# A gated-scan attention block and a routed expert layer on one core: elementwise work moved between engines, the spread of the expert weights regrouped, new orders

## The chip, the cores and the metric

One core of a Trainium2 chip runs the whole program. The metric is device time in microseconds of that core, the median of several executions. The kernel is written engine by engine: TensorE (PE, PEld for its weight loads), VectorE (DVE), ScalarE (ACT), GpSimd (POOL) and SyncE (SP, which only issues DMAs) each have one queue of instructions in a fixed order, and wait for each other on semaphores.

## The reference, cut to what matters

The input is 8 sequences of 256 tokens with 128 features. Layer norms without scale ("n0" to "n5" in the kernel) stand around both parts.

```python
x = L0_attn_x
x = x + _layernorm(_L0_attn_ref(_layernorm(x), ...))
x = x + _layernorm(_L0_ffn_ref(_layernorm(x), router_w, router_b, expert_weights))

def _L0_attn_ref(x, ...):
    q, k, v, a = x @ Wq, x @ Wk, x @ Wv, x @ Wa      # a is complex, two halves
    a_c = sigmoid(abs(a)) * exp(1j * angle(a))
    g = x @ Wg
    h = scan over the sequence: h[t] = a_c[t] * h[t-1] + k[t] * v[t]
    y = groupnorm_complex(q * h) * gn_scale + gn_bias   # 32 groups of 4 features
    y = ((y * silu(g)) @ Wo).real
    x = layernorm(x + y) * ln1_scale + ln1_bias
    out = x + (gelu(x @ W1 + b1) @ W2 + b2)
    return layernorm(out) * ln2_scale + ln2_bias

def _L0_ffn_ref(tokens, ...):
    logits = tokens @ router_w.T + router_b             # 8 experts
    w = the two largest of softmax(logits), scaled to sum 1
    return sum over the two experts of w * (tokens @ expert_weights[e])
```

## The kernel before, in words

The 2048 tokens are cut into C = 4 chunks of N = 512 columns (two sequences each, `SEQ = 2`); a tile of 128 partitions x 512 columns is the unit of nearly all work. A chunk has TC = 4 token tiles of 128. Features lie on the partitions in the attention part ("xnT", lines 683 to 685), tokens on the partitions in the norms.

The program is a list of steps, "step/chunk", one list for each engine: the strings TENSOR, SCALAR, VECTOR and GPSIMD (lines 28 to 84). Every engine runs its own list from front to back; "@b" in TENSOR names the PSUM bank (of eight) into which the step writes. Before TensorE writes a bank again it waits until the reader of the last content is done (`readers`, line 503, and line 525 on). So the four strings fix the order of all work; nothing else does. Each step waits for its inputs by semaphores.

One chunk goes through these steps. stats0, moments0 (VectorE), scale0 (GpSimd: variance plus epsilon to the power -1/2, lines 411 to 433), normed0 (VectorE, line 848), turn0 (four transposes), xnT (ScalarE copies them out of PSUM). re_a, im_a, k, v, g, q are one matmul of 512 columns each. The gate's magnitude and angle: re_sq, im_sq, re_abs, lnm, mag, log, inverse, decay, angle on ScalarE, mag2 (line 854), den (859), sign_inv (862), tangent (868), sign_mu (871) on VectorE. turns (GpSimd, line 461) scales the angle; sum (line 881) is its running sum; whole (GpSimd, line 466) adds and so rounds to whole turns; frac (886) subtracts. frac_abs, cosine, sine follow on ScalarE. kv, kv_cos (896), kv_sin (900), scan_re, scan_im (905), q_re, q_im (911), y_parts (919), im_sums (923, 926) are VectorE's; y (GpSimd, line 482) adds the two parts of y; norm0, norm1 (743, ScalarE) square. means (TensorE, lines 560 to 569) sums groups; means on VectorE (lines 929 to 939) makes mean and variance; factors (GpSimd, lines 467 to 479) makes scale and offset of the group norm; y_normed (750, ScalarE) applies them; gated (943) multiplies with the gate. attn (lines 575, 576) multiplies with Wo and adds x. squares1 (674), sums1 (819), scale1, normed1 (669), turn1, x1T (764) make the next norm and turn it; hidden0 to 3 (585), gelu0 to 3 (770), mlp0 to 3 (598) with mlpx (591) are the MLP; squares2, sums2, scale2, normed2 its norm. mul2 and add2 (GpSimd, line 448) apply ln2_scale and ln2_bias; stats3, moments3, scale3 and x2 (949) are the outer norm and residual.

The expert part: turn4, x2T, logits, then the routing on VectorE in steps route0 to route15 (lines 963 to 1028: 32 columns and less), with tanh on ScalarE. split (GpSimd, lines 487 to 497) cuts each token weight into PARTS = 3 bfloat16 numbers; turnw (line 633) transposes the 3 x 8 columns; wT copies them to SBUF, 24 rows x 512; spread0 to 7 (line 640) multiply with a 0/1 matrix `pick` and so put the weight of one expert on all 128 partitions, one PSUM bank each. weigh0 to 7 (line 1036) multiply it with the tokens, and expert0 to 7 (line 647: four matmuls of 128 columns) accumulate over the experts in one bank. squares5, sums5, scale5, normed5 (790) and out (GpSimd, line 485) are the last norm and the residual of chunks 0 to 2; chunk 3 has base (GpSimd, line 455) and last_sum (VectorE, line 1044) in their place. SyncE stores a chunk when it is made (lines 363 to 372), the last in two halves.

Constants: `ident` is made by GpSimd before its list (lines 377 to 382); the steps constants and selectors (GpSimd, lines 385 to 410) make `restart`, `groups`, `centre`, `first_e`, `pick` and `ident_b`. center (GpSimd, lines 434 to 441) takes the mean off the rows of Wo and W2; fold and we0, we1 (TensorE and VectorE) treat other weights. warm (line 537) is 30 transposes of `ident` that nothing uses, first in TensorE's list.

## Time and profile before

| what | value |
|---|---|
| median of 3 runs | 174.63 us (172.85 to 174.83) |
| the profiled execution | 174.04 us |
| its span, first to last instruction | 172.3 us |
| mean granted TensorE clock | 0.913 |
| VectorE busy | 141.7 us (82%) |
| TensorE busy | 136.7 us (79%) |
| ScalarE busy | 92.7 us (54%) |
| GpSimd busy | 85.9 us (50%) |

An engine's busy time is the union of its instructions' durations; instructions of one engine overlap by some 0.1 us, so a duration is longer than the step from one start to the next. A wait that an engine spends inside an instruction that has been started counts as busy. Of the 40 digits in a row of the page each is a slice of 4.3 us, in tenths busy.

### The profile page before, as it was taken

The numbers are of one execution on the slowest core, as the hardware profiler recorded it, in microseconds if no ns is written. First come the engines' busy times: TensorE is split into PE (matmuls) and PEld (weight loads), VectorE is DVE, ScalarE is ACT, GpSimd is POOL, SyncE is SP. The second block draws the span as 40 slices with busy tenths as digits, with TensorE's granted clock in tenths as the row PEclk, the third lists the DMA queues.
The fourth block names the chain that finished last, engine by engine and source line by source line (L and its number), as shares of the span: only waits on it lengthen the run. The fifth ranks groups of instructions, "written<-read, shape, count | busy, mean of one in ns | idle before, by whom it ended". The sixth has DMA issues, their size and how long they took to land.

```text
span 172.3 us, 2613 instructions
## 1 busy us (share of the span) xinstructions
PE 136.7 (79%) x749; PEld 95.4 (55%) x749; DVE 141.7 (82%) x421; ACT 92.7 (54%) x182; POOL 85.9 (50%) x147
## 2 busy tenths in 40 slices
PE   6889597805871279989793998997999999999950
PEld 6745243203250243975582586764877868779840
DVE  1798998999988968897897979989999998982432
ACT  2069597998498739883966536536141111440140
POOL 1699935012706560168667775492455441852242
PEclk9999789975599656999999699999999999999997
DMA  5690000000000000000000000000000000022004
GB/s 154 186 270 18 2 0 0 4 0 0 2 0 0 0 2 0 0 6 0 0 0 0 0 4 0 0 2 2 4 0 0 0 6 0 0 61 65 0 3 119
DMA packets 7295, 3.91 MB, mean 23 GB/s; under 512 B 481, under 2 KB 7154, under 8 KB 7282
## 3 DMA queue, kind: packets, MB, share of 16 engines
q1 hardware_dynamic: 7282, 3.75, 7.5%
q8 instruction: 6, 0.10, 0.3%
q14 instruction: 7, 0.06, 0.1%
HBM read 2.70 MB, written 1.05 MB: 22 GB/s over the span
## 4 chain that ended last, share of the span: by engine, by line
PE 33%; DVE 32%; issue 10%; POOL 10%; ACT 8%; SPq 3%; DMA 1%; POOLq 1%; DVEq 0%; ACTq 0%
PE ps L647 13%; PE ps L640 4%; PE ps L585 4%; PE ps L598 4%; POOL rstd L428 3%; DVE mu L926 3%; DVE y_two L919 3%; DVE kv L923 2%; DVE xn_tok L848 2%; DVE x_tok L949 2%; PE ps L522 2%; DVE turned L881 2%; POOL gw L472 1%; POOL gw L476 1%; ACT y_two L750 1%
## 5 line engine op out<-in xcount | busy, mean ns | idle before, releaser
L428 POOL TENSOR_TENSOR rstd<-veps,power 128x4 f32<-128x4 f32 x24 | 25.2, 1049 | 1.6
L585 PE MATMUL ps<-g_two,w 128*128 128x512 f32 x32 | 18.5, 704 | 1.9 <-ACT g_two L764 1.0
L674 ACT ACTIVATE squares<-ps 128x512 f32<-128x512 f32 x12 | 7.2, 597 | 16.0 <-PE ps L647 12.4
L565 PE MATMUL ps<-gst,groups 128*128 128x6 f32 x8 | 1.8, 302 | 14.3 <-DVE gst L926 14.3
L585 PEld LDWEIGHTS ps<-g_two,w 128*128 128x128 f32 x32 | 6.6, 230 | 8.2 <-issue 6.4
L819 DVE TENSOR_REDUCE square_sum<-squares 128x4 f32<-128x512 f32 x12 | 8.2, 681 | 3.4 <-ACT squares L674 3.2
L565 PEld LDWEIGHTS ps<-gst,groups 128*128 128x128 f32 x8 | 1.6, 250 | 16.2 <-issue 16.2
L640 PE MATMUL ps<-wT,pick 24*128 24x512 bf16 x32 | 10.5, 381 | 0.0
L803 DVE BATCH_NORM_STATS2 bn<-x_tok 128x6 f32<-128x128 f32 x32 | 6.9, 279 | 4.2 <-DMA x_tok<-in_L_attn_x_dram 4.1
L679 ACT ACT_TABLE_LOAD x8 | 10.3, 1283 | 0.1
L905 DVE TENSOR_TENSOR_SCAN g_two<-mu,g_two 128x512 f32<-128x512 f32 x8 | 9.7, 1217 | 0.1
L482 POOL TENSOR_TENSOR y_two<-y_two 128x512 f32<-128x512 f32 x4 | 5.4, 1356 | 8.6 <-DVE gst L919 8.6
L472 POOL TENSOR_TENSOR gw<-gvar,power 128x2 f32<-128x2 f32 x4 | 4.7, 1182 | 9.5 <-DVE gvar L939 9.5
L421 POOL TENSOR_SCALAR veps<-mv 128x4 f32<-128x4 f32 x12 | 3.3, 275 | 11.2 <-DVE mv L842 10.7
L647 PE MATMUL ps<-we,g_two 128*128 128x128 f32 x64 | 8.7, 283 | 0.0
L575 PE MATMUL ps<-ident,xnT 128*128 128x128 f32 x32 | 6.3, 279 | 2.7 <-DVE y_two L943 2.7
L421 POOL TENSOR_SCALAR veps<-square_sum 128x4 f32<-128x4 f32 x8 | 2.3, 283 | 12.2 <-DVE square_sum L819 11.9
L575 PEld LDWEIGHTS ps<-ident,xnT 128*128 128x128 f32 x32 | 5.0, 191 | 6.0 <-issue 6.0
L783 ACT ACTIVATE wT<-ps 24x512 bf16<-24x512 bf16 x4 | 2.3, 587 | 11.1 <-PE ps L633 11.1
L647 PEld LDWEIGHTS ps<-we,g_two 128*128 128x128 f32 x64 | 7.7, 191 | 1.0 <-issue 0.9
L559 PE MATMUL ps<-xnT,wk 128*128 128x512 f32 x8 | 5.9, 834 | 2.1 <-DVE b1n L837 2.1
L848 DVE TENSOR_SCALAR xn_tok<-x_tok,mv,rstd 128x128 f32<-128x128 f32 x16 | 7.0, 566 | 0.4 <-POOL rstd L428 0.4
(193 smaller groups left out, 437.0 us busy)
## 6 DMA issues: line engine op xcount, KB each, us to landing
x_tok<-in_L_attn_x_dram SPq DMA_DIRECT2D x4, 256.0 KB, 3.4
out_dram<-y_two SPq DMA_DIRECT2D x3, 256.0 KB, 2.3
w<-in_L_attn_W_dram SPq DMA_DIRECT2D x2, 256.0 KB, 2.9
we<-_ffn_expert_weights_dram SPq DMA_DIRECT2D x1, 512.0 KB, 4.9
out_dram<-y_two SPq DMA_DIRECT2D x2, 128.0 KB, 1.8
wa<-in_L_attn_Wa_dram SPq DMA_DIRECT2D x1, 128.0 KB, 3.1
wk<-in_L_attn_Wk_dram SPq DMA_DIRECT2D x1, 64.0 KB, 2.7
...
```

What stands on the lines that cost most here:

```text
L428: pool.tensor_tensor(rstd[:, n, tl(c)], veps[:, n, tl(c)], power[:, :], ALU.pow).then_inc(rs_ok[n], 1)
L575: pe.matmul(bank("attn", c)[:, tok(k)], xnT[:, c, tok(k)], ident[:, :], start=True, stop=False)
L585: pe.matmul(bank(step, c), w1[:, P * f:P * (f + 1)], x1T[:, c, :], start=True, stop=True).then_inc(h_ps, 1)
L598: ins = pe.matmul(bank("mlpx", c)[:, tok(k)], hid[f][:, c, tok(k)], w2[:, f, :], start=False, stop=(f == NF - 1), skip_group_check=True)
L640: pe.matmul(bank(step, c), pick[:, e, :], wT[:, c, :], start=True, stop=True).then_inc(wb_ps, 1)
L647: ins = pe.matmul(bank("expert0", c)[:, tok(k)], xs[e][:, c, tok(k)], we[:, e, :], start=(e == 0 and k == 0), stop=(e == E - 1), skip_grou ...
L674: act.activation(squares[:, c, :], source, ACT.Square, scale=D ** -0.5).then_inc(sq_ok[n], 1)
L679: act.preload_act_table_set(loaded)
L803: ins = dve.bn_stats(bn[:, n, TC * c + k, :], tile_of(k))
L819: dve.tensor_reduce(out=square_sum[:, n, tl(c)], in_=tiles(squares[:, c, :]), op=ALU.add, axis=AX.X).then_inc(ss_ok[n], 1)
L848: ins = dve.tensor_scalar(xn_tok[:, t, :], x_tok[:, t, :], mv[:, 0, t, 0:1], rstd[:, 0, t:t + 1], ALU.subtract, ALU.mult)
L905: dve.tensor_tensor_scan(g[:, c, :], mu[:, c, :], g[:, c, :], 0.0, ALU.mult, ALU.add).then_inc(done, 1)
```

## The change

It moves steps between engines and changes the orders.

- From GpSimd to VectorE: whole, y, mul2, add2, center. From GpSimd to ScalarE: turns, base. out and normed5 go; base and last_sum now serve all four chunks, so SyncE waits for four increments for each chunk.
- constants and selectors go. VectorE makes `restart`, `first_e`, `every`, `in_group`, `centre` and `groups` ahead of its list, from `ident`; ScalarE makes `ident_b` and `pick` ahead of its own.
- means leaves VectorE: ScalarE copies the group means out of PSUM, and factors on GpSimd has seven dependent steps instead of four.
- squares5 and sums5 give way to sqacc5: ScalarE squares four pieces of 128 columns and sums each in the same step.
- split writes each part four times, with a zero part behind the three, so that turnw gives 4 x 32 rows. A spread step now issues four matmuls, on rows 0 to 31, 32 to 63, 64 to 95 and 96 to 127, into four banks (its "@3452" names four). There are spread0 and spread1 for each chunk.
- All four orders are new. warm stands behind means/0; in ScalarE's order the table sets alternate less late on (sine/3 ahead of gelu0/0).

The diff, cut to its core (of the orders only pieces; their other words are permuted):

```diff
+turn0/0@0 cols/0@1 im_a/0@2 turn0/1@3 re_a/0@4 re_a/1@5 im_a/1@6 k/0@7 v/0@0 k/1@1 v/1@3 turn0/2@7 fold/0@0
...
+means/1@2 attn/0@0 q/2@4 v/2@2 we0/0@6 we1/0@1 v/3@7 attn/1@3 turn1/0@0 hidden0/0@2 hidden1/0@5 hidden2/0@7
+mlpx/0@0 hidden3/0@2 mlp0/0 q/3@4 mlp1/0 means/2@5 mlp2/0 turn1/1@7 mlp3/0 hidden0/1@2 mlpx/1@3 hidden1/1@5
...
+mlp3/2 turn1/3@0 expert0/0@1 turn4/1@6 hidden0/3@3 mlpx/3@0 logits/1@6 hidden1/3@4 hidden2/3@5 hidden3/3@7
+mlp0/3 spread1/0@2364 mlp1/3 expert1/0 mlp2/3 expert2/0 mlp3/3 turnw/1@5 expert3/0 turn4/2@7 spread0/1@2365
+expert4/0 logits/2@7 expert0/1@4 spread1/1@2360 expert1/1 expert5/0 expert2/1 expert6/0 expert3/1 expert7/0
...
-scale0/0 scale0/1 constants/0 scale0/2 scale0/3 selectors/0 center/0 turns/0 turns/1 whole/0 whole/1 y/0
-factors/0 turns/2 scale1/0 turns/3 whole/2 y/1 factors/1 whole/3 scale1/1 y/2 factors/2 scale2/0 mul2/0 add2/0
-scale1/2 scale3/0 y/3 factors/3 scale2/1 scale4/0 mul2/1 add2/1 split/0 scale1/3 scale3/1 scale2/2 scale4/1
-mul2/2 add2/2 split/1 scale3/2 scale4/2 scale2/3 mul2/3 add2/3 split/2 scale3/3 scale4/3 scale5/0 split/3 base/3
-out/0 scale5/1 out/1 scale5/2 out/2 scale5/3
+scale0/0 scale0/1 scale0/2 scale0/3 factors/0 factors/1 scale1/0 scale1/1 factors/2 scale2/0 scale1/2 scale3/0
+factors/3 scale4/0 scale2/1 split/0 scale1/3 scale3/1 scale2/2 scale4/1 scale3/2 split/1 scale2/3 scale4/2
+scale3/3 split/2 scale4/3 split/3 scale5/0 scale5/1 scale5/2 scale5/3
...
-        pick = sb("pick", [PARTS * E, E, P], BF16)
+        pick = sb("pick", [P, E, P], BF16)
+        every = sb("every", [P, E])
+        in_group = sb("in_group", [P, D // GROUP])
...
-        wsp = sb("wsp", [P, C, TC, PARTS, E], BF16)
+        wsp = sb("wsp", [P, C, TC, ROWS, PARTS + 1, E], BF16)
         wrest = sb("wrest", [P, C, 2, TC, E])
-        wT = sb("wT", [PARTS * E, C, N], BF16)
+        wT = sb("wT", [P, C, N], BF16)
...
-                if step == "constants":
-                    pool.memset(restart[:, :, :], 1.0).then_inc(mk, 1)
-                    pool.memset(groups[:, :], 1.0 / (GROUP * S)).then_inc(mk, 1)
-                    pool.memset(pick[:, :, :], 0.0).then_inc(mk, 1)
-                    pool.memset(first_e[:, :, :], 1.0).then_inc(mk, 1)
-                    pool.memset(half_pi[:, :], math.pi / 2)
-                    pool.wait_ge(mk, 5)
-                    pool.tensor_scalar(centre[:, :], ident[:, :], 1.0, -1.0 / D, ALU.mult, ALU.add)
-                    pool.memset(first_e[:, :, 0:1], 0.0)
-                    pool.memset(restart[:, :, 0:1], 0.0).then_inc(consts, 1)
-
-                    gv = groups[:, :].rearrange("p (g j) -> p g j", j=GROUP)
-                    pool.affine_select(out=gv, in_=gv, compare_op=ALU.is_ge, fill=0.0, base=0,
-                                       pattern=[[-GROUP, D // GROUP], [0, GROUP]],
-                                       channel_multiplier=1).then_inc(mk, 1)
-                    pool.wait_ge(mk, 6)
-                    pool.affine_select(out=gv, in_=gv, compare_op=ALU.is_ge, fill=0.0, base=GROUP - 1,
-                                       pattern=[[GROUP, D // GROUP], [0, GROUP]],
-                                       channel_multiplier=-1).then_inc(consts, 1)
-                elif step == "selectors":
-                    for n in range(PARTS):
-                        pool.affine_select(out=pick[:, :, :], in_=pick[:, :, :], compare_op=ALU.not_equal,
-                                           fill=1.0, base=-E * n, pattern=[[-1, E], [0, P]],
-                                           channel_multiplier=1).then_inc(mk, 1)
-                        pool.wait_ge(mk, 7 + n)
-                    pool.tensor_copy(ident_b[:, :], ident[:, :]).then_inc(consts, 1)
-                elif step.startswith("scale"):
+                if step.startswith("scale"):
...
-                    pool.tensor_tensor(w[:, 2, :], gvar[:, c, :], power[:, 0:SEQ], ALU.pow).then_inc(gp, 1)
-                    pool.wait_ge(gp, 3 * c + 1)
+                    m, w, v = gmean[:, c], gw[:, c], gvar[:, c, :]
+                    pool.tensor_tensor(w[:, 0:2, :], m[:, 0:2, :], m[:, 0:2, :], ALU.mult)
+                    pool.tensor_scalar(v, m[:, 2, :], 1.0, EPS_GROUP, ALU.mult, ALU.add).then_inc(gp, 1)
+                    pool.wait_ge(gp, 6 * c + 1)
+                    pool.tensor_tensor(v, v, w[:, 0, :], ALU.subtract).then_inc(gp, 1)
+                    pool.wait_ge(gp, 6 * c + 2)
+                    pool.tensor_tensor(v, v, w[:, 1, :], ALU.subtract).then_inc(gp, 1)
+                    pool.wait_ge(gp, 6 * c + 3)
+                    pool.tensor_tensor(w[:, 2, :], v, power[:, 0:SEQ], ALU.pow).then_inc(gp, 1)
+                    pool.wait_ge(gp, 6 * c + 4)
                     pool.tensor_tensor(gn_a[:, c, :], w[:, 2, :], gn_s.to_broadcast([P, SEQ]), ALU.mult).then_inc(gp, 1)
-                    pool.wait_ge(gp, 3 * c + 2)
+                    pool.wait_ge(gp, 6 * c + 5)
                     pool.tensor_tensor(w[:, 3, :], m[:, 0, :], gn_a[:, c, :], ALU.mult).then_inc(gp, 1)
-                    pool.wait_ge(gp, 3 * c + 3)
+                    pool.wait_ge(gp, 6 * c + 6)
                     pool.tensor_tensor(gn_c[:, c, :], gn_b.to_broadcast([P, SEQ]), w[:, 3, :],
                                        ALU.subtract).then_inc(gn_ok, 1)
-                elif step == "y":
-                    pool.wait_ge(pr_ok, SEQ * (c + 1))
-                    pool.tensor_tensor(y_re[:, c, :], y_re[:, c, :], y_part[:, c, :], ALU.add).then_inc(y_ok, 1)
...
+                    for n in range(PARTS):
+                        four = rest.unsqueeze(2).to_broadcast([P, TC, ROWS, E])
+                        ins = pool.tensor_copy(wsp[:, c, :, :, n, :], four)
+                        if n < PARTS - 1:
+                            ins.then_inc(sp, 1)
+                            pool.wait_ge(sp, 2 * (PARTS - 1) * c + 2 * n + 1)
+                            pool.tensor_tensor(wrest[:, c, n], rest, wsp[:, c, :, 0, n, :], ALU.subtract).then_inc(sp, 1)
+                            pool.wait_ge(sp, 2 * (PARTS - 1) * c + 2 * n + 2)
+                            rest = wrest[:, c, n]
+                    ins.then_inc(wsp_ok, 1)
...
 
-                    e = int(step[-1])
                     pe.wait_ge(wT_ok, c + 1)
-                    pe.matmul(bank(step, c), pick[:, e, :], wT[:, c, :], start=True, stop=True).then_inc(wb_ps, 1)
+                    for i in range(ROWS):
+                        rows_i = slice(K4 * i, K4 * (i + 1))
+                        pe.matmul(ps[:, bank_of[step, c][i], :], pick[rows_i, ROWS * int(step[-1]) + i, :],
+                                  wT[rows_i, c, :], start=True, stop=True,
+                                  tile_position=(K4 * i, 0)).then_inc(wb_ps, 1)
...
+            act.wait_ge(ident_ok, 1)
+            act.activation(ident_b[:, :], ident[:, :], ACT.Copy).then_inc(pick_ok, 1)
+            act.wait_ge(every_ok, 1)
+            act.activation(pick[:, :, :], every[:, :].unsqueeze(2).to_broadcast([P, E, P]), ACT.Copy).then_inc(pick_ok, 1)
...
+                elif step == "turns":
+
+                    act.wait_ge(ang_ok, c + 1)
+                    act.activation(ang[:, c, :], ang[:, c, :], ACT.Copy, scale=1.0 / math.pi).then_inc(turn_ok, 1)
+                elif step == "means":
+                    act.wait_ge(gm_ps, c + 1)
+                    act.activation(gmean[:, c].rearrange("p k s -> p (k s)"), bank("means", c)[:, 0:3 * SEQ],
+                                   ACT.Copy).then_inc(gm_ok, 1)
...
-                elif step == "squares5":
-                    squared(5, c, e_ps, bank("expert0", c))
+                elif step == "sqacc5":
+                    act.wait_ge(e_ps, c + 1)
+                    for k in range(TC):
+                        t = TC * c + k
+                        ins = act.activation(squares[:, c, tok(k)], bank("expert0", c)[:, tok(k)], ACT.Square,
+                                             scale=D ** -0.5, accum_out=square_sum[:, 5, t:t + 1])
+                    ins.then_inc(ss_ok[5], 1)
+                elif step == "base":
+                    act.wait_ge(x2_ok, c + 1)
+                    act.wait_ge(sh_ok, c + 1)
+                    for k in range(TC):
+                        t = TC * c + k
+                        ins = act.activation(n1_tok[:, t, :], x2_tok[:, t, :], ACT.Identity, bias=shift[:, 3, t:t + 1])
+                    ins.then_inc(base_ok, 1)
...
+            dve.memset(restart[:, :, :], 1.0).then_inc(ones_ok, 1)
+            dve.memset(first_e[:, :, :], 1.0).then_inc(ones_ok, 1)
+            dve.wait_ge(ones_ok, 2)
+            dve.memset(first_e[:, :, 0:1], 0.0)
+            dve.memset(restart[:, :, 0:1], 0.0).then_inc(restart_ok, 1)
+            dve.wait_ge(ident_ok, 1)
+            dve.tensor_reduce(out=every[:, :], in_=ident[:, :].rearrange("p (q e) -> p e q", e=E), op=ALU.add,
+                              axis=AX.X).then_inc(every_ok, 1)
+            dve.tensor_reduce(out=in_group[:, :], in_=ident[:, :].rearrange("p (g j) -> p g j", j=GROUP), op=ALU.add,
+                              axis=AX.X).then_inc(inga_ok, 1)
+            dve.tensor_scalar(centre[:, :], ident[:, :], 1.0, -1.0 / D, ALU.mult, ALU.add).then_inc(centre_ok, 1)
+            dve.wait_ge(inga_ok, 1)
+            dve.tensor_scalar(groups[:, :].rearrange("p (g j) -> p g j", j=GROUP),
+                              in_group[:, :].unsqueeze(2).to_broadcast([P, D // GROUP, GROUP]), 1.0 / (GROUP * S), 0.0,
+                              ALU.mult, ALU.add).then_inc(groups_ok, 1)
...
+                elif step == "center":
+                    dve.wait_ge(wsum_ok, 2)
+                    dve.tensor_scalar(w_minus[:, :], w_sum[:, :], -1.0 / D, 0.0, ALU.mult, ALU.add).then_inc(wminus_ok, 1)
+                    dve.wait_ge(wminus_ok, 1)
+                    for f in range(1 + NF):
+                        w = wo[:, :] if f == 0 else w2[:, f - 1, :]
+                        ins = dve.tensor_scalar(w, w, 1.0, w_minus[:, f:f + 1], ALU.mult, ALU.add)
+                    ins.then_inc(wc_ok, 1)
...
+                elif step == "whole":
+
+                    dve.wait_ge(sum_ok, c + 1)
+                    dve.tensor_scalar(ang[:, c, :], phase[:, c, :], 1.0, ROUND, ALU.mult, ALU.add).then_inc(whole_ok, 1)
...
+                elif step == "y":
+                    dve.wait_ge(pr_ok, SEQ * (c + 1))
+                    dve.tensor_tensor(y_re[:, c, :], y_re[:, c, :], y_part[:, c, :], ALU.add).then_inc(y_ok, 1)
...
+                elif step in ("mul2", "add2"):
+
+                    ready, done, by, op = ((n2_ok, u2_ok, s2_bc, ALU.mult) if step == "mul2" else
+                                           (u2_ok, a2_ok, b2_bc, ALU.add))
+                    dve.wait_ge(s_bc, 16 * 3)
+                    dve.wait_ge(ready, c + 1)
+                    dve.tensor_tensor(a2_tok[:, tl(c), :], a2_tok[:, tl(c), :],
+                                      by[:, :].unsqueeze(1).to_broadcast([P, TC, D]), op).then_inc(done, 1)
...
-                    dve.wait_ge(base_ok, 1)
+                    dve.wait_ge(base_ok, c + 1)
```

## Rows read from the trace of the kernel before

**Rows 1.** The page, parts 1, 2 and 4.
```profile
PE 136.7 (79%) x749; PEld 95.4 (55%) x749; DVE 141.7 (82%) x421; ACT 92.7 (54%) x182; POOL 85.9 (50%) x147
...
DVE  1798998999988968897897979989999998982432
...
PE 33%; DVE 32%; issue 10%; POOL 10%; ACT 8%; SPq 3%; DMA 1%; POOLq 1%; DVEq 0%; ACTq 0%
```

**Rows 2.** Stretches: length, busy us of PE, PEld, DVE, ACT, POOL, then granted clock, DMA.
```profile
30.00:40.00 10.00, 3.84 (x9) 1.22 (x7) 9.87 (x21) 9.95 (x20) 1.37 (x1) 0.83 0.01 2
36.00:39.00 3.00, 0.00 (x0) 0.00 (x0) 3.00 (x9) 3.00 (x8) 1.01 (x1) 0.61 0.00 0
64.00:67.00 3.00, 2.91 (x4) 1.40 (x5) 1.83 (x4) 2.98 (x5) 0.20 (x1) 0.50 0.00 0
120.00:130.00 10.00, 10.00 (x78) 8.16 (x77) 9.56 (x43) 3.35 (x9) 5.09 (x13) 1.00 0.01 2
150.00:172.30 22.30, 16.16 (x124) 13.51 (x122) 9.90 (x18) 5.21 (x13) 7.71 (x10) 0.94 0.16 48
```

**Rows 3.** Lines 926 and 961: duration ns min/median/max, first and last start.
```profile
L926 DVE CUSTOM_DVE_ANT_0 mu<-g_two,turned x8: 416/422/1484, 38.2 to 90.9; 128x256 f32<-128x256 f32 x8
...
L961 DVE TENSOR_TENSOR ro<-ro,rb_bc x4: 192/390/887, 100.3 to 143.6; 128x32 f32<-128x32 f32 x4
```

**Rows 4.** Timeline of VectorE and GpSimd: start us, us, instruction.
```profile
14.75 3.95 POOL L406 TENSOR_SCALAR_AFFINE_SELECT pick<-pick 24x1024 bf16<-24x1024 bf16 x3
...
15.10 2.66 DVE L848 TENSOR_SCALAR xn_tok<-x_tok,mv,rstd 128x128 f32<-128x128 f32 x4
...
37.99 1.37 POOL L482 TENSOR_TENSOR y_two<-y_two 128x512 f32<-128x512 f32 x1 [8.61 <-DVE gst L919]
...
38.17 1.48 DVE L926 CUSTOM_DVE_ANT_0 mu<-g_two,turned 128x256 f32<-128x256 f32 x1
```

**Rows 5.** Groups by line, VectorE: busy us, mean ns, idle before.
```profile
L819 DVE TENSOR_REDUCE square_sum<-squares 128x4 f32<-128x512 f32 x12 | 8.2, 681 | 3.4 <-ACT squares L674 3.2
...
L848 DVE TENSOR_SCALAR xn_tok<-x_tok,mv,rstd 128x128 f32<-128x128 f32 x16 | 7.0, 566 | 0.4 <-POOL rstd L428 0.4
...
L926 DVE CUSTOM_DVE_ANT_0 mu<-g_two,turned 128x256 f32<-128x256 f32 x8 | 5.9, 735 | 0.0
...
L1044 DVE SCALAR_TENSOR_TENSOR y_two<-ps,rstd,n_tok 128x128 f32<-128x128 f32 x4 | 1.1, 343 | 1.4 <-POOL rstd L428 1.4
```

**Rows 6.** Timeline, the last weigh of VectorE.
```profile
164.19 0.69 DVE L1036 TENSOR_TENSOR g_two<-ps,turned 128x512 f32<-128x512 f32 x1 [0.71 <-PE ps L640]
```

**Rows 7.** Timeline, the group norm of chunk 0, and one step of chunk 3.
```profile
41.62 0.17 DVE L932 COPY gmean<-ps 128x6 f32<-128x6 f32 x1
...
42.52 1.49 POOL L472 TENSOR_TENSOR gw<-gvar,power 128x2 f32<-128x2 f32 x1 [3.16 <-DVE gvar L939]
...
46.51 1.09 ACT L750 ACTIVATE y_two<-y_two,gn_c,gn_a 128x256 f32<-128x256 f32 x2 [0.67 <-POOL gn_c L478]
...
95.22 0.71 POOL L472 TENSOR_TENSOR gw<-gvar,power 128x2 f32<-128x2 f32 x1 [1.48 <-DVE gvar L939]
```

**Rows 8.** Groups by line, TensorE and ScalarE.
```profile
L640 PE MATMUL ps<-wT,pick 24*128 24x512 bf16 x32 | 10.5, 381 | 0.0
...
L669 ACT ACTIVATE a_tok<-ps,rstd 128x128 f32<-128x128 f32 x16 | 4.6, 370 | 3.0 <-POOL rstd L428 3.0
...
L743 ACT ACTIVATION_READ_ACCUMULATOR waste<-g_two 128x1 f32 x8 | 1.7, 208 | 0.0
```

**Rows 9.** The chain that ended last: start us, us, what.
```profile
153.59 7.34 PE ps L647 x64
```

**Rows 10.** Timeline, the start of TensorE's dense stretch and the end.
```profile
64.09 5.30 PE L585 MATMUL ps<-g_two,w 128*128 128x512 f32 x8 [0.96 <-ACT g_two L764]
...
166.20 0.60 ACT L674 ACTIVATE squares<-ps 128x512 f32<-128x512 f32 x1 [0.55 <-PE ps L647]
...
169.56 0.89 SPq L371 DMA_DIRECT2D out_dram<-y_two  x2
```

201 lines of the change are left out of this document (72 added, 129 removed).

## The prediction

> **What bounds the kernel now.** I read the page first. VectorE is busy 141.7 us of the 172.3 us span (82%) and TensorE 136.7 us (79%); the chain that ended last is one third TensorE, one third VectorE, 10% GpSimd [rows 1]. So two engines bound it in turn, and the stretches tell where [rows 2]. Up to about 64 us TensorE is half idle (3.84 us busy in the stretch from 30 to 40 us, and nothing at all from 36 to 39) while VectorE (9.87 of 10) and ScalarE (9.95 of 10) are full. From 64 us on TensorE is dense, beside VectorE at 9.56 of 10 in the stretch from 120 to 130 us. From 150 us on TensorE alone works off a backlog: VectorE has 9.9 us of work in the last 22.3 us, because it waits for the spreads and experts.
>
> The second thing to see is that VectorE's busy time is not all work. Line 926 takes 0.42 us at the median and 1.48 us at worst; line 961, a 32-column addition, takes 0.19 us at best and 0.89 at worst [rows 3]. The timeline shows what stands beside the slow ones: line 926 takes 1.48 us while GpSimd adds y for 1.37 us, and the four normed0 instructions take 2.66 us while GpSimd makes the selectors for 3.95 us [rows 4]. They start together and end together, so one waits for the other. The trace agrees here with the Trainium skill (SBUF — State Buffer, section SBUF: two separate sides): a VectorE instruction with two SBUF inputs, or one in a two-port mode, and a GpSimd instruction that reads SBUF exclude each other for a whole instruction.
>
> **The change, part by part.** Everything is set against the profiled execution: 174.04 us, of which 172.3 is span and 1.74 lies around it; it stands 0.6 us under the median of 174.63.
>
> *The end of the collisions.* Thirteen groups of VectorE instructions have members far above their own undisturbed time; the rows of the two largest stand here, and line 961 for the small ones. I take mean less undisturbed, times the count [rows 3, 5]: line 926, 8 x (735 - 420) ns = 2.5 us; line 848, 7.0 us busy for sixteen, where an undisturbed 128-column instruction costs 0.28 (four of line 1044 in 1.1 us), 2.5 us; lines 923 and 919, 1.4 and 1.5; the small routing lines 961, 977, 987, 990 and 1022, 0.7 to 1.2 each, 4.8 together; 949, 1.1; 859, 0.9; 886 and 881, 0.4 each. Sum 15.5 us. All stood beside selectors, whole, y, mul2, add2 or out, and these leave GpSimd. What stays there has 2 to 128 columns. I take all 15.5, and 10 as the low end.
>
> *What VectorE gets.* y x4, mul2 and add2 x8, two SBUF inputs, 512 columns: such an instruction has 0.69 us of duration [rows 6], and neighbours overlap by 0.08 (four of line 1044, 0.343 each, take 1.1 [rows 5]), so 12 x 0.61 = 7.3 us. whole x4, one input and constants: no row has it on VectorE; between 0.28 (128 columns, line 1044) and 0.69 (512 columns), I take the 512-column value, 4 x 0.61 = 2.4. center, six instructions of up to 128 columns at 0.28 = 1.5. last_sum for three more chunks, 3 x 1.1 = 3.4 [rows 5]. The constants, some 2 us, lie before the first x tile arrives, when VectorE idles (its first slice is at a tenth [rows 1]); if that cover is gone they cost 2. It loses sums5 (4 x 0.68 = 2.7 [rows 5]) and the four means (copy at 41.62, GpSimd's next step at 42.52: 0.75 each, 3.0 [rows 7]). Net +8.9. VectorE's busy time then falls from 141.7 to 141.7 - 15.5 + 8.9 = 135.1.
>
> *What ScalarE gets.* turns x4, base (16 pieces), sqacc5 for squares5 and normed5, the copies of the constants. Pieces of 128 columns cost 4.6 / 16 = 0.29 and the read of the accumulator 0.2 [rows 8]. Sum +2.4 +4.6 +7.7 -2.4 -4.5 +1.5 = +9. Of the nine table loads two go (counted from the two orders: sine/3 and gelu0/1 no longer alternate); I leave them out of the sum. ScalarE goes from 92.7 to at most 102 and does not bound the whole, but it is full between 30 and 40 us [rows 2], and turns stands there. It replaces a trip to GpSimd and back by one instruction on the engine that made the angle: no loss, perhaps 0.5 us gained per trip.
>
> *The spreads.* 32 instructions, 10.5 us busy, 381 ns each, overlapping to some 0.32 [rows 8]. Now eight times four, each on 32 rows. If the four run side by side, eight times 0.4 = 3.2 us remain and TensorE gains 7.0. If they run one after another it gains nothing. The trace has no such quadruple, so the ends are 0 and 7; I take 7.0, since the four use different rows of the array and write different banks. By the Trainium skill (TensorE: Matmul & The Clock Gate, Part 3: Packing small matmuls) a fourfold row packing at 512 columns measured 3.07 times; by that figure the gain is 6.8. Against the change speaks its page TensorEngine Tiling (Tiling Modes, Key Properties): a change of tiling mode drains the engine, and there are sixteen such changes here. No row shows that price.
>
> *The warm-up.* 30 transposes leave the start and stand behind means/0. TensorE now idles until the first normed tile comes. In its idle stretch from 36 to 39 us the granted clock fell (0.61 in the mean), and from 64 to 67 us it was 0.50 [rows 2], that is 1.2 GHz. So the start may run at half clock: two times four transposes and three 512-column matmuls lead to the first squares, 20 x 0.115 (64 matmuls of 128 columns take 7.34 [rows 9]) = 2.3 us, and up to +2.3. ScalarE is the longer there; I take +1. In the new place they lie in the stretch in which TensorE did nothing, and I cost them at nothing: VectorE needs some 10 us of chunk 1 before means/1 can start. Without that cover they cost 30 x 0.115 = 3.5, at half clock 6.9.
>
> *The group norm.* factors on GpSimd grows from four steps to seven; it took from 42.52 to 46.51 with four [rows 7]; its power step alone was 1.49 us there and 0.71 in chunk 3, so it waited behind VectorE. I add 1.5 us per chunk; from 0 to 4. VectorE has other chunks' work meanwhile.
>
> *The sum, by the two bounds.* TensorE: the dense stretch starts at 64.09 with hidden0/0 and ends at 166.20, 102.1 us [rows 10]. Up to 64 us VectorE gains about 10 of the 15.5 and pays about 6 of its additions (whole, y, center, less two means); less the cold start and the longer factors some 1.8 us are left for the moment at which hidden0/0 starts: 62.3. Behind it 7.0 us of spreads are gone, attn/1 (16 matmuls at 7.34 / 64 = 0.115, 1.8 us [rows 9]) is done before it, and of the 3 us at half clock [rows 2] half is gained, 1.5. TensorE ends at 62.3 + 102.1 - 10.3 = 154.1. Behind it came 6.1 us; sqacc5 (4 x 0.48 = 1.9) for squares and sums (1.3) makes it 6.7. Span 160.8.
>
> VectorE: 3.5 us before it starts, 135.1 less the last 1.1, and idle time inside: 172.3 - 141.7 = 30.6, less 3.5 and 12.4 [rows 2] = 14.7. Behind its last weigh lie 1.3 us of TensorE [rows 6, 10] and the 6.7. Span 160.3, or 153 with half the idle time. Both bounds meet near 160.8, and 1.74 more is 162.5 us.
>
> **The rivals.** (a) The spreads don't overlap, or PE waits for four free banks at once: TensorE keeps its 7.0 us, 169.5. For it: eight banks, and each spread0 and spread1 must have four of them. Against it: only a TensorE that is dense pays, and the order fills. (b) The orders fill the holes as well: VectorE's idle time is halved (153 + 1.7 = 154.7) and the dense stretch starts 4 us earlier still (162.5 - 4 = 158.5); the later decides, 158.5. For it: the idle pieces of VectorE are mostly waits for GpSimd and back. (c) The front is bound by ScalarE and trips between engines, so VectorE's saving turns into idle time there, and in the second part the shorter TensorE waits for VectorE, which has taken mul2, add2 and last_sum and lost sums5: 4.9 + 3.4 - 2.7 = 5.6 of the 7.0 us are used up, 174.0 - 1.4 = 172.6. (d) Slower: GpSimd's small steps wait behind VectorE, which is now the one that holds the ports. The power step took 0.8 us more in chunk 0 than in chunk 3 [rows 7]. Seven steps of factors plus two or three of the scales, 0.8 more each, are 7 to 8 us per chunk in y_normed, and ScalarE's queue stands behind it. Four chunks cost 30 us, half of it hidden: 162.5 + 15 = 177.5. It decides from 3 us per chunk that nothing covers; below that the other chunks hide it.
>
> **How the numbers follow.** My forecast has 0.50, (a) 0.15, (b) 0.20, (c) 0.10, (d) 0.05. About 2% is what can be told from no change: faster is below 171.1. That holds the forecast, (b) and most of (a): 0.83. (c) and the rest of (a) make 0.12 within 2%, (d) 0.05. The range reaches from below (b), between its two bounds, to just past (a): 156 to 170.
>
> **What would show it.** Right: VectorE busy 133 to 137, line 926 with a maximum under 0.5 us, the spreads at some 0.4 us for four, TensorE's end about 12 us earlier, GpSimd under 50 us busy. The bound is wrong if TensorE has gaps over 1 us after 70 us whose releaser is VectorE (c) or a bank; (a) if the four starts of a spread lie 0.2 us or more apart; (d) if y_normed waits over 3 us for gn_c. The start is wrong if the first 15 us run at full clock.

## The result, and the profile after

The changed kernel takes 153.53 us (median of 4 runs, 151.65 to 153.96) against 174.73 us for the kernel before on the same chip: a ratio of 0.878, with a 95% interval from 0.869 to 0.887. It is 21.2 us faster. The forecast was 162.5 us in a range from 156 to 170: the direction was right, the size was not, and the time lies below the range.

The profiled execution took 151.65 us, of which 149.8 are span; it is the fastest of five, at a mean granted clock of 0.965, where the others have 0.951 to 0.955 and 151.6 to 152.1 us of span, so what is read from it lies some 1.9 us under the median. Its page, parts 1, 2 and 4, to be set beside [rows 1]:

```profile
PE 119.6 (80%) x749; PEld 90.4 (60%) x749; DVE 133.3 (89%) x443; ACT 94.7 (63%) x222; POOL 53.6 (36%) x118
...
DVE  4793899999999999999499999899999999999923
...
PEclk9999999599869999999999999999999999999995
...
DVE 40%; PE 17%; POOL 14%; issue 12%; ACT 11%; DMA 2%; POOLq 1%; SPq 1%; DVEq 0%; ACTq 0%
```

VectorE's busy time is 133.3 us where 135.1 was forecast; the sum of work was nearly right. What was not: VectorE is now idle for 149.8 - 133.3 = 16.5 us in the whole span, where it was idle for 30.6. The row of tenths shows it as a line of 9s with one 4 in it (the 1.9 us wait for y_normed at 72 to 74 us), and the chain that ended last has moved from a third TensorE to 17%.

Stretches (columns as in [rows 2]):

```profile
30.00:40.00 10.00, 7.04 (x19) 2.84 (x17) 10.00 (x23) 9.97 (x20) 0.00 (x0) 1.00 0.00 1
...
64.00:67.00 3.00, 3.00 (x17) 2.04 (x17) 3.00 (x14) 3.00 (x9) 1.90 (x2) 1.00 0.00 0
120.00:130.00 10.00, 8.95 (x80) 8.03 (x80) 9.62 (x41) 3.50 (x15) 2.75 (x8) 1.00 0.00 1
130.00:149.80 19.80, 13.17 (x116) 12.09 (x114) 13.79 (x52) 3.91 (x25) 5.88 (x13) 0.91 0.19 54
```

The last stretch is the telling one. In [rows 2] VectorE had 9.9 us of work in the last 22.3 us and TensorE worked off a backlog; now VectorE has 13.8 in 19.8, and TensorE (8.95 of 10 between 120 and 130 us, where it had 10.00) waits for VectorE once for 1.05 us there. The backlog is gone.

VectorE's instructions no longer wait inside for GpSimd's large ones. The two lines of [rows 3], now 928 and 963, duration min/median/max:

```profile
L928 DVE CUSTOM_DVE_ANT_0 mu<-g_two,turned x8: 418/420/423, 35.5 to 80.8; 128x256 f32<-128x256 f32 x8
```
```profile
L963 DVE TENSOR_TENSOR ro<-ro,rb_bc x4: 193/193/194, 87.3 to 126.6; 128x32 f32<-128x32 f32 x4
```

The maxima were 1484 and 887 ns. Groups by line, after (busy us, mean ns | idle before), beside [rows 5, 8]:

```profile
L846 DVE TENSOR_SCALAR xn_tok<-x_tok,mv,rstd 128x128 f32<-128x128 f32 x16 | 4.4, 335 | 0.0
...
L595 PE MATMUL ps<-wT,pick 32*128 32x512 bf16 x32 | 3.2, 384 | 0.0
...
L944 DVE TENSOR_TENSOR a_tok<-a_tok,b_bc 128x512 f32<-128x512 f32 x4 | 2.8, 690 | 0.2
L933 DVE TENSOR_TENSOR y_two<-y_two 128x512 f32<-128x512 f32 x4 | 2.7, 686 | 0.0
...
L884 DVE TENSOR_SCALAR turned<-turned 128x512 f32<-128x512 f32 x4 | 1.7, 420 | 0.0
```

The 32 spread matmuls still take 384 ns each, but 3.2 us together: four run side by side. Of the steps that VectorE took over, y, mul2 and add2 cost 0.69 us each, as forecast; whole (line 884) costs 0.42. Set line against line, the thirteen groups of the prediction have lost 15.1 us of busy time, where 15.5 were forecast.

The start of the timeline, after:

```profile
7.78 1.09 PE L476 MATMUL ps<-ident,xn_tok 128*128 128x128 f32 x4 [7.78 <-DVE xn_tok L846]
...
12.27 2.26 PE L505 MATMUL ps<-xnT,wa 128*128 128x512 f32 x4
...
14.34 0.69 DVE L852 TENSOR_TENSOR mu<-mu,turned 128x512 f32<-128x512 f32 x1 [2.25 <-ACT mu L650]
```

TensorE does nothing for the first 7.78 us, and VectorE later waits 2.25 us for what the first matmuls lead to.

Waits of VectorE, the kernel before and after (us in total, times, longest):

```profile
DVE y_two L1036 <- PE ps L640: 5.4, 1, 5.4
DVE bn L803 <- DMA x_tok<-in_L_attn_x_dram: 4.1, 2, 3.5
DVE square_sum L819 <- ACT squares L674: 3.2, 3, 1.9
DVE y_two L943 <- ACT y_two L750: 2.2, 2, 1.5
DVE g_two L900 <- ACT turned L735: 1.7, 1, 1.7
```
```profile
DVE y_two L1046 <- POOL rstd L409: 3.3, 1, 3.3
DVE mu L852 <- ACT mu L650: 2.2, 1, 2.2
DVE y_two L937 <- ACT y_two L720: 1.9, 1, 1.9
DVE bn L793 <- DMA x_tok<-in_L_attn_x_dram: 1.7, 2, 1.0
```

The waits for a spread, for ScalarE's squares and for the sine are all gone; the one for y_normed is not (2.2 before, 1.9 after). The 3.3 at the top of the second list is the end, behind the last expert.

TensorE's dense stretch, from hidden0/0 to the last expert, before and after (columns as in [rows 2]):

```profile
64.09:166.20 102.11, 95.05 (x616) 72.73 (x616) 84.44 (x284) 47.39 (x104) 51.67 (x90) 0.97 0.02 6
```
```profile
60.22:143.83 83.61, 79.53 (x598) 66.78 (x598) 77.94 (x291) 43.55 (x123) 36.56 (x80) 1.00 0.03 8
```

It is 18.5 us shorter, where I forecast 10.3. VectorE is busy for 93% of it (77.94 of 83.61), where it was 83%.

### The profile page after: what moved, and what is told of

Read it like the earlier page. It is cut to its first block, busy times and chain, and to the rows that moved or that the text cites. A ratio compares the mean times of both kernels' runs of the same rounds, so it can differ in the third digit from the quotient of the medians.

```text
span 149.8 us, 2634 instructions
## 1 busy us (share of the span) xinstructions
PE 119.6 (80%) x749; PEld 90.4 (60%) x749; DVE 133.3 (89%) x443; ACT 94.7 (63%) x222; POOL 53.6 (36%) x118
## 3 DMA queue, kind: packets, MB, share of 16 engines
HBM read 2.70 MB, written 1.05 MB: 25 GB/s over the span
## 4 chain that ended last, share of the span: by engine, by line
DVE 40%; PE 17%; POOL 14%; issue 12%; ACT 11%; DMA 2%; POOLq 1%; SPq 1%; DVEq 0%; ACTq 0%
PE ps L604 8%; POOL rstd L409 6%; DVE bn L793 3%; DVE a_tok L944 3%; PE ps L539 3%; DVE x_tok L951 2%; DMA x_tok<-in_L_attn_x_dram 2%; DVE g_two L913 2%; DVE y_two L921 2%; DVE square_sum L809 2%; POOL wsp L442 1%; PE ps L508 1%; DVE mv L840 1%; POOL veps L402 1%; PE ps L476 1%
## 5 line engine op out<-in xcount | busy, mean ns | idle before, releaser
L539 PE MATMUL ps<-g_two,w 128*128 128x512 f32 x32 | 15.8, 605 | 1.0 <-ACT g_two L746 1.0
L420 POOL TENSOR_TENSOR gw<-gmean 128x4 f32<-128x4 f32 x4 | 2.0, 508 | 34.3 <-ACT gmean L686 34.2
L731 ACT ACTIVATE squares<-ps 128x128 f32<-128x128 f32 x16 | 4.2, 277 | 9.2 <-PE ps L604 9.2
L476 PE MATMUL ps<-ident,xn_tok 128*128 128x128 f32 x16 | 3.4, 351 | 7.8 <-DVE xn_tok L846 7.8
L508 PE MATMUL ps<-xnT,wa 128*128 128x512 f32 x8 | 6.2, 863 | 2.8 <-ACT xnT L647 2.8
L476 PEld LDWEIGHTS ps<-ident,xn_tok 128*128 128x128 f32 x16 | 2.6, 187 | 9.4 <-issue 9.4
L636 ACT ACTIVATE squares<-ps 128x512 f32<-128x512 f32 x8 | 4.7, 593 | 5.2 <-PE ps L552 4.3
L539 PEld LDWEIGHTS ps<-g_two,w 128*128 128x128 f32 x32 | 5.3, 190 | 4.3 <-issue 4.0
L739 ACT ACTIVATE n_tok<-x_tok,shift 128x128 f32<-128x128 f32 x16 | 5.1, 397 | 4.2 <-DVE x_tok L951 4.2
L1046 DVE SCALAR_TENSOR_TENSOR y_two<-ps,rstd,n_tok 128x128 f32<-128x128 f32 x16 | 4.4, 345 | 3.3 <-POOL rstd L409 3.3
```

The lines of the kernel that those rows point to most:

```text
L476: ins = pe.transpose(b[:, tok(k)], src[:, TC * c + k, :], ident[:, :])
L508: pe.matmul(bank("im_a", c), wa[:, D:2 * D], xnT[:, c, :], start=True, stop=True).then_inc(ai_ps, 1)
L539: pe.matmul(bank(step, c), w1[:, P * f:P * (f + 1)], x1T[:, c, :], start=True, stop=True).then_inc(h_ps, 1)
L636: act.activation(squares[:, c, :], source, ACT.Square, scale=D ** -0.5).then_inc(sq_ok[n], 1)
L739: ins = act.activation(n1_tok[:, t, :], x2_tok[:, t, :], ACT.Identity, bias=shift[:, 3, t:t + 1])
```

## The experiments

My theory on reading this: the time now goes by VectorE; what it gained came from the end of the collisions, and the new orders turned that into time. Rivals: TensorE's shorter work (parallel spreads) is the gain; or the moves alone are, whatever the order. Ratios are to the kernel before, on the same chip.

**1. The four matmuls of a spread on the same rows.**

```diff
-                        rows_i = slice(K4 * i, K4 * (i + 1))
+                        rows_i = slice(0, K4)
...
-                                  tile_position=(K4 * i, 0)).then_inc(wb_ps, 1)
+                                  tile_position=(0, 0)).then_inc(wb_ps, 1)
```

> The changed kernel, but the four matmuls of a spread all on rows 0 to 31, so that they can only run one after another. Theory TensorE-bound: TensorE's busy time rises by 6.5 us (10.5 against 3.2 before and after the change) or more, and the time by nearly as much, 153.5 to 159.5 or above. Theory VectorE-bound: TensorE has room (4 us of idle in its dense stretch), the time rises by 1 to 3 us.

154.48 us (0.889, 0.882 to 0.897). Groups by line:

```profile
L595 PE MATMUL ps<-wT,pick 32*128 32x512 bf16 x32 | 8.3, 377 | 0.0
```

The spreads cost 8.3 us instead of 3.2, and the kernel only 1.0 us more. One quadruple takes 1.03 us here, and 0.40 in the changed kernel: the row groups do run side by side. In this order their 5 us are worth 1, if anything: the interval overlaps that of the changed kernel. TensorE now leads the chain that ended last (51%, where it had 17%), so little of its slack is left.

**2. whole, y, mul2 and add2 back on GpSimd, all else as changed.**

```diff
-                    dve.tensor_tensor(y_re[:, c, :], y_re[:, c, :], y_part[:, c, :], ALU.add).then_inc(y_ok, 1)
+                    pool.tensor_tensor(y_re[:, c, :], y_re[:, c, :], y_part[:, c, :], ALU.add).then_inc(y_ok, 1)
...
```

> The changed kernel with its new orders, but whole, y, mul2 and add2 on GpSimd again, before their consumers. Theory collisions: VectorE loses 8.9 us of own work (1.7 + 2.7 + 5.5 less overlaps) and gets some 12 us of waiting inside its instructions back, with idle time for the trips; the time rises by 6 to 12 us, and lines 925, 928, 963 show maxima over 0.8 us. Theory orders: the moves matter little once the orders are new, the time stays within 3 us.

161.42 us (0.929, 0.921 to 0.937), 7.9 us slower than the changed kernel. Its page:

```profile
PE 124.3 (79%) x749; PEld 94.4 (60%) x749; DVE 132.1 (84%) x427; ACT 94.9 (60%) x222; POOL 72.2 (46%) x134
```

VectorE has 16 instructions less, which had 9.9 us by line in the changed kernel, and is busy for only 1.2 us less: some 7 to 8 us of waiting inside its instructions are back. Its idle time rises from 16.5 to 25.6 us (157.7 us of span less 132.1), 3.9 of it in waits for add2 on GpSimd. Waits inside instructions and trips to GpSimd come back together here.

**3. Only useless work on GpSimd.** The changed kernel with 16 instructions of 512 columns more on GpSimd, at the same places. They read `restart` and write a buffer that nobody reads. Twelve are additions, as shown; the four in whole's place multiply by a constant and add one.

```diff
+                elif step.startswith("dummy"):
...
+                    pool.wait_ge(ready, SEQ * (c + 1) if n == 1 else c + 1)
+                    r = restart[:, :, :].rearrange("p s t -> p (s t)")
+                    pool.tensor_tensor(idle_work[:, 4 * c + n, :], r, r, ALU.add)
```

> The changed kernel, with 16 instructions of 512 columns added on GpSimd that read a constant and write to unused space, at the places and behind the same waits as whole, y, mul2 and add2 in the run with four steps back on GpSimd. Nobody waits for them; GpSimd's own later steps do. So only the collisions come back, without the trips. Theory collisions: VectorE gets back 8 us of waiting inside its instructions and the time rises by 5 to 8 us over 153.5. Theory trips (idle time of VectorE for results of GpSimd made the 8 us of that run): it rises by 2 us or less.

161.25 us (0.920, 0.912 to 0.927). The page, and two groups by line:

```profile
PE 123.8 (77%) x749; PEld 92.9 (58%) x749; DVE 139.4 (87%) x443; ACT 95.3 (59%) x222; POOL 71.0 (44%) x134
...
L940 DVE CUSTOM_DVE_ANT_0 mu<-g_two,turned 128x256 f32<-128x256 f32 x8 | 4.2, 521 | 0.0
...
L864 DVE TENSOR_TENSOR mu<-mu,turned 128x512 f32<-128x512 f32 x4 | 3.6, 896 | 3.4 <-ACT mu L662 2.8 <-ACT turned L665 0.6
```

Nobody waits for this work, and still it costs 7.7 us: VectorE's busy time grows by 6.1 with the same 443 instructions, and its idle time from 16.5 to 20.9 (160.3 us of span less 139.4; the steps of GpSimd that it does wait for come later). That is 10.5 us between the profiled executions (the changed kernel's lies under its median, this one 0.8 over), and 7.7 between the medians. So the price of large work on GpSimd is shown without trips: 6.1 us inside VectorE's instructions, the rest behind them. That experiment 2 costs about the same (7.9) is in part chance: there VectorE is rid of some 9 us of own work and pays for trips in its place. What the two show together is that the four steps gained by leaving GpSimd, although VectorE had to do them; how much of it is the end of the waits inside instructions and how much the end of the trips isn't separated.

**4. Useless work on VectorE.** The changed kernel with eight additions of 512 columns more on VectorE, in the second half.

```diff
+                elif step == "dummy":
+                    r = restart[:, :, :].rearrange("p s t -> p (s t)")
+                    for j in range(2):
+                        dve.tensor_tensor(idle_work[:, 2 * c + j, :], r, r, ALU.add)
```

> The changed kernel with eight additions of 512 columns more on VectorE that nothing uses, two each behind x2/0, weigh3/0, weigh3/1 and weigh3/2. Line 944 has 0.69 us for such an instruction and neighbours overlap by 0.08, so VectorE gets 8 x 0.61 = 4.9 us more. If VectorE bounds the second half, most of it is paid: 153.5 + 4 to 5 = 157.5 to 158.5 (ratio to the kernel before 0.90 to 0.91). If TensorE bounds it, or the waits in the last 10 us set the end, less than 1.5 us is paid (under 155).

158.16 us (0.906, 0.896 to 0.916). VectorE is busy for 138.0 us, 4.7 more; the span of the profiled execution is 4.7 more (154.5 for 149.8) and the median 4.6 more: paid in full. More work on VectorE in the second half goes straight into the time.

**5. The moves with the orders of before.** The changed division of the work, each moved step just ahead of its consumer in the orders of before; a spread is one matmul on 32 rows, since the old TENSOR order has no four banks for it.

```diff
-                    for i in range(ROWS):
-                        rows_i = slice(K4 * i, K4 * (i + 1))
...
+                    pe.matmul(bank(step, c), pick[0:K4, int(step[-1]), :],
+                              wT[0:K4, c, :], start=True, stop=True).then_inc(wb_ps, 1)
```

> The changed kernel's division of work between the engines, but single spreads and the orders of the kernel before, with each moved step put just ahead of its consumer. Theory moves: VectorE busy 135 or less, and its idle time falls too because the trips to GpSimd are gone; the time is 162 to 167. Theory orders and spreads: the moves alone give 2 to 4 us, 170 to 173.

177.42 us (1.016, 1.005 to 1.026): with the same work on each engine, but for TensorE's spreads, it is slower than the kernel before, by 0.5 to 2.6%; certain is that it isn't faster. Its page and VectorE's waits:

```profile
PE 141.7 (81%) x749; PEld 99.3 (56%) x749; DVE 136.6 (78%) x443; ACT 98.8 (56%) x224; POOL 51.9 (30%) x118
```
```profile
DVE y_two L937 <- ACT y_two L720: 12.5, 4, 3.6
DVE y_two L1038 <- PE ps L596: 5.4, 1, 5.4
```

VectorE's busy time falls by 5.1 us, and line 928's mean is 0.42 us, as in the changed kernel, so the waits inside instructions are gone here too. But VectorE now waits up to 3.6 us in each chunk for y_normed, where the kernel before waited 2.2 us in all. This is the place that rival (d) named. Its cause is a small part at most: in chunks 0 and 3 the steps of factors take 2.6 us (0.19 to 0.20 each, the power 0.70), so none of them waits behind VectorE, and in chunks 1 and 2 single steps of 0.53 to 1.19 us add 0.8 and 1.0. VectorE reaches gated sooner, and the trip through ScalarE, GpSimd and back stands open. The 5.4 us for a spread near the end are the same as before.

**6. The same with the trip covered.** means three to five places earlier in ScalarE's order, gated four places later in VectorE's, in each chunk; the pieces for chunk 0:

```diff
 k/2 re_sq/3
+means/0
 lnm/2 mag/2 lnm/3 mag/3 k/3
-means/0
 y_normed/0
...
 scan_im/1 den/3 q_re/1
-gated/0
 q_im/1 sign_inv/2 sign_inv/3 tangent/2
+gated/0
 tangent/3 sums1/0
```

> The run of the moves with old orders, but with ScalarE's copy of the group means 3 to 5 places earlier and gated 4 places later in VectorE's order, nothing else. Theory group-norm chain: VectorE's 12.5 us of idle before gated shrink to 3 or less and the time falls by 7 to 10 us, to 168 to 170, under the kernel before. Theory that the old orders are tight everywhere: something else is late in its place and the time stays above 174.

177.4 us, with a ratio of 1.008 (1.002 to 1.014), where 168 to 170 was expected: a miss, and no clear difference from experiment 5. The wait has only moved on. Groups by line:

```profile
L809 DVE TENSOR_REDUCE square_sum<-squares 128x4 f32<-128x512 f32 x8 | 5.4, 681 | 11.6 <-ACT squares L636 11.6
```

VectorE now waits 11.6 us for squares1, which stands behind the later gated. Two moved steps didn't mend the old order; the wait turned up at the next place.

**7. Shorter spreads in the kernel before.** Each spread makes a quarter of its columns; the kernel leaves out the rest of the weights.

```diff
-                    pe.matmul(bank(step, c), pick[:, e, :], wT[:, c, :], start=True, stop=True).then_inc(wb_ps, 1)
+                    pe.matmul(bank(step, c)[:, 0:P], pick[:, e, :], wT[:, c, 0:P], start=True, stop=True).then_inc(wb_ps, 1)
```

> The kernel before, but each of the 32 spreads computes 128 of its 512 columns (three quarters of the spread weights are left out, so the output is not the reference's). TensorE loses 32 x 0.24 = 7.5 us. Theory TensorE-bound before the change (the forecast's sum): the time falls by 6 to 8 us, to 167 to 168. Theory VectorE-bound: it falls by 1 to 3 us.

171.47 us (0.980, 0.973 to 0.987). TensorE is busy for 6.3 us less (130.4) and the kernel gains 3.0, at the upper end of what was expected if VectorE bounds. So even in the kernel before, TensorE's time was worth half its price.

**8. and 9. The warm-up.** The 30 transposes at both places, and at the start only.

```diff
+warm/0@0
 turn0/0@0 cols/0@1 im_a/0@2
...
 means/0@4
-warm/0@4
+warm/1@4
```
```diff
+warm/0@0
 turn0/0@0 cols/0@1 im_a/0@2
...
 means/0@4
-warm/0@4
```

> The changed kernel with 30 transposes at the start as well. Theory cold start: the first matmuls run at full clock, VectorE's 2.25 us of idle at 12 us shrinks, the time falls by 1 to 2.5 us. Rival: ScalarE is the longer there, the time stays within 0.5 us.

> The changed kernel with the 30 transposes at the start and none behind means/0. If the ones in the middle keep the clock up for attn/0 and what follows, this is 1 us or more slower than with both (151.0); if they do nothing, it is the same within 0.5.

150.99 us (0.868, 0.862 to 0.873) and 151.11 us (0.863, 0.858 to 0.868). Timeline of the second:

```profile
1.51 5.17 PE L491 MATMUL ps<-ident 128*128 128x128 f32 x30 [1.51 <-POOL ident L387]
...
7.62 0.63 PE L476 MATMUL ps<-ident,xn_tok 128*128 128x128 f32 x4 [0.94 <-DVE xn_tok L846]
...
12.35 0.69 DVE L852 TENSOR_TENSOR mu<-mu,turned 128x512 f32<-128x512 f32 x1 [0.41 <-ACT mu L650]
```

mag2/0 starts at 12.35 instead of 14.34. Against the profiled execution of the changed kernel experiment 9 still has 1.9 us of this lead when gated/0 starts (46.16 for 48.05), but only 0.6 at hidden0/0 (59.62 for 60.22) and at the end; between the medians it is 2.4. The granted clock tells where the lead goes: from 48 to 51 us it is 1.00 in that execution, and 0.50 in those of experiments 8 and 9 alike, so the 16 matmuls of attn/0 take 3.6 us there and 1.9 in the other. In experiment 1, which starts at half speed as the changed kernel does, the clock is 0.58 in this stretch too, and hidden0/0 starts at 61.99, 2.4 us behind experiment 9. So the warm-up at the start is worth 2.4 us where the clock falls in both, and the 1.9 us by which the changed kernel's profiled execution lies under the median come from this stretch, as far as the kept traces tell.

The transposes in the middle do nothing that can be measured in the time (150.99 and 151.11). Without them the clock is at half from 40 us on:

```profile
40.00:50.00 10.00, 3.39 (x16) 3.42 (x17) 10.00 (x25) 9.40 (x19) 4.63 (x13) 0.50 0.00 0
```

With them it is 0.64 to 0.79 from 39 to 48 us and then at half all the same. Up to 48 us half speed costs nothing: TensorE has 3.4 us of work in these 10, and VectorE is full.

**10. and 11. Less on VectorE.** Onto experiment 9: three, then five of the eight sums of squares leave VectorE; ScalarE sums while it squares.

```diff
+                elif step in ("sqacc1", "sqacc2"):
+                    for k in range(TC):
...
+                                             ACT.Square, scale=D ** -0.5, accum_out=square_sum[:, n, t:t + 1])
+                    ins.then_inc(sa_ok[n], 1)
```

> The changed kernel with the warm-up at the start only (it took 151.1), and in addition three of the eight sums of squares leave VectorE: for squares1/3, squares2/2 and squares2/3 ScalarE squares four pieces of 128 columns and sums each in the same step (4 x 0.48 = 1.9 us instead of 0.6). VectorE loses 3 x 0.68 = 2.0 us, ScalarE gains 3.9 in a stretch where it is busy 3 to 5 of 10 us. If VectorE bounds, 149 to 149.5. If the chain through ScalarE and GpSimd to normed2 bounds, 150.5 to 151.5, since this chain gets longer by 1.3 - 0.7 = 0.6 us each time.

> As the run before, with squares1/2 and squares2/1 as well: VectorE loses 5 x 0.68 = 3.4 us against the kernel with the warm-up at the start only, ScalarE gains 6.5 us, two of them between 70 and 90 us, where it is busy 6 to 7 of 10. If VectorE bounds throughout, 148. If ScalarE's gelu steps are then late for TensorE, no more than the run before, or up to 1 us less.

151.11 us (0.868, 0.862 to 0.874) and 150.63 us (0.865, 0.858 to 0.873). VectorE is busy for 132.0 and 131.0 us instead of 133.4, less of a fall than the 2.0 and 3.4 expected, and the time gives back next to nothing. The two are of one chip and differ by 0.5 us; against experiment 9, of another chip, the ratios tell no difference. The chain that ended last in experiment 11:

```profile
PE 36%; DVE 28%; issue 11%; ACT 10%; POOL 7%; SPq 4%; DMA 1%; POOLq 1%; DVEq 0%; ACTq 0%
```

TensorE leads it again (23% in experiment 9), but this alone doesn't show the cause: between 110 and 120 us TensorE is busy for 9.68 and 9.77 of 10 us in experiments 10 and 11, less than the 9.96 of experiment 9. The other cause, named in the expectation, is that the way from the squares through ScalarE and GpSimd to normed2 gets longer by 0.6 us each time; its range of 150.5 to 151.5 was met. Neither was tried by itself. What is shown: in the second half more work on VectorE costs its full price, and work moved from there to ScalarE gains nothing that can be told. The versions of experiments 8 to 11 all beat both kernels, at 150.6 to 151.1 us.

## Where the 21 us went

Medians in us. "Old division" with the old orders is the kernel before; with the new orders it is experiment 2, in which only the four 512-column steps are back on GpSimd and every other move (constants, selectors, center, turns, base, out, normed5, means, sums5) stays made. "New division" is the change's. So it isn't a full square.

| | old orders | new orders |
|---|---|---|
| old division | 174.7 | 161.4 |
| new division, spreads one after another | 177.4 | 154.5 |
| new division, spreads side by side | | 153.5 |

All moves alone, in the old orders: +2.7 (experiment 5; the spreads one after another). The new orders with all but the four steps moved: -13.3 (with the parallel spreads and the warm-up's new place in it, some 1.0 of gain and 2.4 of loss; how much of it is the orders and how much the other moves, such as the end of the selectors beside normed0, 2.6 us of VectorE's busy time, was not separated). Both: -21.2. So the four steps' move is worth -7.9 in an order that keeps VectorE fed, and the whole set of moves nothing or less in the old one. The terms don't add up; they condition each other.

## Why the prediction was wrong, step by step

**Right.** VectorE's busy time (135.1 forecast, 133.3 measured, inside my 133 to 137), built from collisions and additions. Line 926's maximum under 0.5 us (0.423). The spreads: 7.0 us off TensorE forecast, 10.5 - 3.2 = 7.3 measured, four in 0.40 us. The two costs of the warm-up had the right sign: a half-speed start (+1 forecast in a range from 0 to 2.3, 2.4 measured, at the upper end), and nothing in the new place. hidden0/0's start: 62.3 forecast, 61.99 in experiment 1 (60.22 in the profiled execution of the changed kernel, with a higher clock from 48 us on).

**The step that failed, on VectorE:** "idle time inside", kept at 14.7 us. Windows from the first stats to the end of the last weigh, and behind it:

```profile
3.29:140.48 137.19, 128.30 (x421) 0.98 0.07 20
140.48:149.80 9.32, 3.65 (x16) 0.80 0.30 85
```

(length, VectorE busy; clock, DMA.) Inside it idles for 137.19 - 128.30 = 8.9 us, so 5.8 of my error is here. (Up to the last weigh the kernel before idled for 161.38 - 139.83 = 21.6 us, from 3.5 to 164.88; the forecast had struck off what lay behind 150 us and kept the rest.) I carried a number over from the old orders into a kernel whose orders I knew to be new. It was a sum of waits that each belong to one place of the old order, and VectorE's list of waits would have shown them one by one: 2.2 us for y_normed, 1.7 for the sine, 1.3 for squares (1.9 more stand at the end), 1.2 and 0.9 for scales. All are trips that another step could cover; the new orders cover most of them. 1.9 us for y_normed and 0.6 for a scale stay, and the start at half speed adds 2.2 for mag2/0. Experiments 5 and 6 show it from the other side: in the old orders VectorE is idle for 39.2 and 38.7 us of the span.

My other 5.7 us of VectorE's path are busy time that I had placed ahead of the last weigh: 134.0, where 128.3 stands there. Of these 1.8 are the total's error (133.3 for 135.1), 1.4 the constants ahead of the first x tile (I knew of their cover, and had them not in the sum; but the total has them), and 2.5 that two of the last_sum steps stand behind the last weigh, not one. For this the end behind it is 9.3 us, not 8.0. The sum: -5.8 - 5.7 + 1.3, and -0.2 for the earlier start, is -10.4, from 160.3 to 149.8 within rounding. Against the median the error is 1.9 us less; that part of the 10.4 is luck of this execution with the clock (experiments 8 and 9).

**The step that failed, on TensorE:** "behind hidden0/0 only 10.3 us go". 18.5 went. By line, in that stretch: spreads 10.45 to 3.16, as forecast; attn (lines 575 and 576) 24 matmuls of each kind before and 16 after, the 1.8 us of attn/1 as forecast; hidden (lines 585 and 539) 18.50 to 15.78, where I gave 1.5 for the clock, which in this stretch went from 0.97 to 1.00; experts 33.62 to 31.59, not in my sum (eight spreads that came one by one between experts became two blocks in each chunk; that this is the cause was not tried by itself); TensorE's idle time from 102.11 - 95.05 = 7.1 to 83.61 - 79.53 = 4.1, not in my sum. I had taken TensorE's stretch for its own work. As I read it, it was in part the shape that VectorE's collisions and waits gave it, and so it shrank when they went. Experiments 1 and 7 price this: 5 us of TensorE work are worth 1 now, 6.3 were worth 3 before.

**Smaller terms.** whole took 0.42 us each, not 0.69: one input and constants is cheaper than two inputs, and I had taken the value of two. That is 0.7 to 1.1 of the 1.8 by which the busy time fell short. (Without the 1.4 us of constants, which my 135.1 doesn't hold, it fell short by 3.2; some 2 of them stay open.) The Trainium skill (VectorE: DVE Perf Modes, section The perf-mode tier table) has the difference: in float32 from SBUF, an instruction with one tensor runs at twice the rate of one with two. The trace agrees in direction, with 420 ns beside 690, a factor of 1.6 at 512 columns, and I had not used it. The tail: sqacc5 1.1 us, not 1.9 (its four squares and reads overlap, 143.87 to 145.01), so the end came 6.0 us behind TensorE instead of 6.7. ScalarE: +9 us forecast, +2.0 measured (94.7); it bounds nothing. The 6.8 us that the prediction works out from the packing factor of 3.07 should read 7.1 (10.5 less 10.5 / 3.07). And in [rows 4] the four normed0 instructions don't start and end with the selectors, as I wrote: they run from 15.10 to 17.76, inside GpSimd's 14.75 to 18.70. That the two wait for each other rests on line 926 and on experiment 3. Two of my signs failed: GpSimd is busy for 53.6 us, not under 50, and TensorE's end came 22.4 us earlier, not 12.

**The rivals.** (a) is out by experiment 1: the four run side by side, and had they not, the price was 1 us and not 7; nor does TensorE wait for banks (0.4 us of idle time ahead of all 32 spreads). (b) was the nearest: half the idle time inside gives VectorE's bound of 153 us of span. Instead of 7.4 of the 14.7 us only 5.8 went, and the busy time ahead of the last weigh was shorter, so 149.8 came out. But I let TensorE's bound decide in (b) too (158.5), and that bound was the wrong one. (c) is out: its sign, a gap of over 1 us for VectorE, was met by a hair (1.05 us once), but TensorE's idle time in the dense stretch fell from 7.1 to 4.1 us where (c) had it grow. (d) is out by its size, not by its mechanism: steps of factors do take longer than their 0.19 us beside VectorE (four of them 0.57 to 1.08 us in chunk 0, one of 1.10 in chunk 1, three of 0.56 to 1.03 in chunk 2, none in chunk 3), 5.3 us in all where (d) had 7 to 8 per chunk. ScalarE waits for them once, for 2.0 us, and VectorE then 1.9 for y_normed in chunk 2; whether that wait would go without them was not tried. The place is real too: the trip over the group norm is what an order that doesn't cover it pays (experiment 5, +2.7 us in all and 12.5 us of waits).
